# Small VectorE operands in PSUM, and the whole second matmul in native fp32

### Which function is being tuned?

```python
def _L0_attn_ref(x, W, b):
    ...
    def step(state, qkv_t):
        q, k, v = jnp.split(qkv_t, 3, axis=-1)
        s_new = state * gc + jnp.einsum('bch,bcm->bhm', k, v * gv)
        att = jnp.einsum('bch,bdh->bcd', q, k) * inv_sqrt_h * Dsub
        denom = jnp.maximum(jnp.abs(att.sum(axis=1)), 1.0)
        att = att / denom[:, None, :]
        out = jnp.einsum('bcd,bdh->bch', att, v) + jnp.einsum('bch,bhm->bcm', q, state) * gq
        return (s_new, out)
    ...

def _L0_ffn_ref(x, Wg, W1, b1, W2, b2):
    ...
    for i in range(K):
        w_in = x * top_p[..., i:i + 1]
        h = jax.nn.gelu(jnp.einsum('btd,edf->ebtf', w_in, W1) + b1[:, None, None, :], approximate=False)
        out = out + jnp.einsum('ebtf,efd->btd', h, W2) + b2_sum
    return out
```

### What does the change do?

All chunks of the second matmul use the native fp32 form; the split, its buffers and its semaphores are gone. The masked scores `att_in` stay in the PSUM bank they came from, and the small tiles `att_neg`, `att_den`, `att_rden`, `top_sum` and `top_rsum` lie in unused columns of the PSUM bank `odd`. The sum of the top two exponentials uses that the first is 1. `minus_shift` and `top_rel` are computed by GpSimd. The transpose of y into `even` waits for the first two tiles of the normalised attention.

```diff
-            def s_high(b, c):
...
-                act.wait_ge(s_ok, b * CHUNKS + (c + 1))
-                round_off(s_hi[:, n % SPLIT_BUFS, :], s[:, c % SBUFS, :], s_hi_ok)
...
-            def s_low(b, c):
-                n = SPLIT_CHUNKS.index(c)
-                low(s_lo[:, n % SPLIT_BUFS, :], s[:, c % SBUFS, :], s_hi[:, n % SPLIT_BUFS, :], s_hi_ok,
-                    b * len(SPLIT_CHUNKS) + (n + 1), s_lo_ok)
...
             def mix(b, par, c):
-                if c in SPLIT_CHUNKS:
-                    n = SPLIT_CHUNKS.index(c)
-                    te.wait_ge(s_lo_ok, b * len(SPLIT_CHUNKS) + (n + 1))
-                else:
-                    te.wait_ge(s_ok, b * CHUNKS + (c + 1))
+                te.wait_ge(s_ok, b * CHUNKS + (c + 1))
                 if c == 0 and not first(b, 2):
                     te.wait_ge(yT_ok, b - 1)
-                ends = dict(start=c == 0, stop=c == CHUNKS - 1)
-                if c in SPLIT_CHUNKS:
-                    mm = passes(acc[par][:], w2_hi[:, n, :], w2_lo[:, n, :], s_hi[:, n % SPLIT_BUFS, :],
-                                s_lo[:, n % SPLIT_BUFS, :], **ends)
-                else:
-                    mm = te.matmul(acc[par][:], w2_sb[:, c, :], s[:, c % SBUFS, :], **ends)
-                mm.then_inc(mixed, 1)
+                te.matmul(acc[par][:], w2_sb[:, c, :], s[:, c % SBUFS, :], start=c == 0, stop=c == CHUNKS - 1
+                          ).then_inc(mixed, 1)
...
+        att_neg, att_den, att_rden = (odd[:, SCORE_W + n * TILES:SCORE_W + (n + 1) * TILES] for n in range(3))
+        top_sum, top_rsum = (odd[:, n * TILES:(n + 1) * TILES] for n in (EXPERTS, EXPERTS + 1))
...
+                dve.tensor_tensor(att[:, r, :], bank[:, 0:SCORE_W], between[:], ALU.mult).then_inc(att_between, 1)
+                dve.wait_ge(att_between, a * SEQS + (r + 1))
                 for n in (2 * r, 2 * r + 1):
-                    dve.tensor_tensor_reduce(att_in[:, n, :], bank[:, diagonal(n)], within[:], 1.0, 0.0,
+                    dve.tensor_tensor_reduce(bank[:, diagonal(n)], bank[:, diagonal(n)], within[:], 1.0, 0.0,
                                              ALU.mult, ALU.add, att_sum[:, n:n + 1]).then_inc(att_in_ok, 1)
-                dve.tensor_tensor(att[:, r, :], bank[:, 0:SCORE_W], between[:], ALU.mult).then_inc(att_between, 1)
...
-                dve.scalar_tensor_tensor(out=att_abs[:], in0=att_sum[:], scalar=-1.0, in1=att_sum[:],
-                                         op0=ALU.mult, op1=ALU.max).then_inc(att_abs_ok, 1)
-                dve.wait_ge(att_abs_ok, a + 1)
-                dve.tensor_scalar(att_den[:], att_abs[:], 1.0, None, ALU.max).then_inc(att_den_ok, 1)
+                dve.tensor_scalar(att_neg, att_sum[:], -1.0, None, ALU.mult).then_inc(att_neg_ok, 1)
+                dve.wait_ge(att_neg_ok, a + 1)
+                dve.scalar_tensor_tensor(out=att_den, in0=att_sum[:], scalar=1.0, in1=att_neg,
+                                         op0=ALU.max, op1=ALU.max).then_inc(att_den_ok, 1)
...
-                    dve.scalar_tensor_tensor(out=here, in0=att_in[:, n, :], scalar=att_rden[:, n:n + 1], in1=here,
+                    here, inner = att[:, n // 2, diagonal(n)], (even, odd)[n // 2][:, diagonal(n)]
+                    dve.scalar_tensor_tensor(out=here, in0=inner, scalar=att_rden[:, n:n + 1], in1=here,
                                              op0=ALU.mult, op1=ALU.add).then_inc(att_ok, 1)
...
+            def shift_of(a):
+                pool.tensor_tensor(minus_mean[:], mean_var[:, :, 0], minus_one[:], ALU.mult).then_inc(minus_mean_ok, 1)
+                pool.wait_ge(minus_mean_ok, a + 1)
+                pool.wait_ge(rstd_ok, a + 1)
+                pool.tensor_tensor(minus_shift[:], minus_mean[:], rstd[:], ALU.mult).then_inc(shift_ok, 1)
...
+                pool.wait_ge(top_ok, a * TILES + TILES)
+                pool.tensor_tensor(top_rel[:], top[:, :, 1], top[:, :, 0], ALU.subtract).then_inc(top_rel_ok, 1)
                 pool.wait_ge(top_rel_ok, a + 1)
-                pool.tensor_tensor(top_exp[:], euler[:], top_rel[:], ALU.pow).then_inc(top_exp_ok, 1)
+                pool.tensor_tensor(top_exp[:, 1], euler[:], top_rel[:], ALU.pow).then_inc(top_exp_ok, 1)
...
-                dve.tensor_tensor(top_sum[:], top_exp[:, :, 0], top_exp[:, :, 1], ALU.add).then_inc(top_sum_ok, 1)
+                dve.tensor_scalar(top_sum, top_exp[:, 1], 1.0, None, ALU.add).then_inc(top_sum_ok, 1)
...
-                dve.tensor_tensor(gate[:], top_exp[:].rearrange("p t k -> p k t"),
-                                  top_rsum[:].rearrange("p (o t) -> p o t", o=1).broadcast_to([P, TOPK, TILES]),
+                dve.tensor_tensor(gate[:], top_exp[:],
+                                  top_rsum.rearrange("p (o t) -> p o t", o=1).broadcast_to([P, TOPK, TILES]),
                                   ALU.mult).then_inc(gate_ok, 1)
...
-                            y_turn(b - 1, att_between, a * SEQS + 1)
+                            y_turn(b - 1, att_ok, a * TILES + 2)
```

More of the change, by code:

```diff
@@ L56 @@
 SBUFS = 8
-SPLIT_CHUNKS = range(0, CHUNKS, 4)
-SPLIT_BUFS = 2
-HI_LAG, LO_LAG = 2, 4
 SCORE_W = 3 * P
 POOL_AT = {"ids": 1, "gather": (2, 4, 6, 8), "rstd": 12, "exp": 20}
-DVE_AT = {"att0": 5, "att1": 6, "att2": 7, "out": 10, "h_mid": 11, "stats": 12, "moments": 13, "shift": 15,
+DVE_AT = {"att0": 5, "att1": 6, "att2": 7, "out": 10, "h_mid": 11, "stats": 12, "moments": 13,
           "x_lo": 19, "top": 21, "gate": 23}
@@ L129, in build @@
         w2_sb = sb("w2_sb", [P, CHUNKS, D])
-        w2_hi = sb("w2_hi", [P, len(SPLIT_CHUNKS), D], F32R)
-        w2_lo = sb("w2_lo", [P, len(SPLIT_CHUNKS), D], F32R)
         wa = sb("wa", [P, 3 * D + EXPERTS])
@@ L141, in build @@
         minus_half = sb("minus_half", [P, tab_tiles])
+        minus_one = sb("minus_one", [P, TILES])
         warm = sb("warm", [P, TILES])
         eps = sb("eps", [P, tab_tiles])
-        euler = sb("euler", [P, TILES, TOPK])
+        euler = sb("euler", [P, TILES])
         tab_room = sb("tab_room", [P, tab_tiles * TAB_W])
@@ L163, in build @@
         rstd = sb("rstd", [P, TILES])
+        minus_mean = sb("minus_mean", [P, TILES])
         minus_shift = sb("minus_shift", [P, TILES])
@@ L167, in build @@
         kT = sb("kT", [P, BLK])
-        att_in = sb("att_in", [P, TILES, P])
         att = sb("att", [P, SEQS, SCORE_W])
         att_sum = sb("att_sum", [P, TILES])
-        att_abs = sb("att_abs", [P, TILES])
-        att_den = sb("att_den", [P, TILES])
-        att_rden = sb("att_rden", [P, TILES])
         h_mid = sb("h_mid", [P, 2, TILES, D])
@@ L178, in build @@
         top = sb("top", [P, TILES, 8])
[L179 to L182, removed]
+        top_rel = sb("top_rel", [P, TILES])
+        top_exp = sb("top_exp", [P, TOPK, TILES])
         gate = sb("gate", [P, TOPK, TILES])
@@ L195, in build @@
         s = tab_room[:, 0:SBUFS * BLK].rearrange("p (n t) -> p n t", n=SBUFS)
-        s_hi = sb("s_hi", [P, SPLIT_BUFS, BLK], F32R)
-        s_lo = sb("s_lo", [P, SPLIT_BUFS, BLK], F32R)
         z = [ctx.enter_context(nc.psum_tensor(f"z{i}", [P, BLK], F32)) for i in range(ZBUFS)]
@@ L222, in build @@
                              "row_xT_psum", "row_xT_ok", "v_psum", "v_ok"))
-        stats_ok, moments_ok, var_eps_ok, rstd_ok, shift_ok, normed = (
-            sem(n) for n in ("stats_ok", "moments_ok", "var_eps_ok", "rstd_ok", "shift_ok", "normed"))
+        stats_ok, moments_ok, var_eps_ok, rstd_ok, minus_mean_ok, shift_ok, normed = (
+            sem(n) for n in ("stats_ok", "moments_ok", "var_eps_ok", "rstd_ok", "minus_mean_ok", "shift_ok", "normed"))
         q_psum, q_ok, k_psum, k_ok = (sem(n) for n in ("q_psum", "q_ok", "k_psum", "k_ok"))
-        scores, att_in_ok, att_abs_ok, att_den_ok, att_rden_ok, att_between, att_ok = (
-            sem(n) for n in ("scores", "att_in_ok", "att_abs_ok", "att_den_ok", "att_rden_ok", "att_between", "att_ok"))
+        scores, att_in_ok, att_neg_ok, att_den_ok, att_rden_ok, att_between, att_ok = (
+            sem(n) for n in ("scores", "att_in_ok", "att_neg_ok", "att_den_ok", "att_rden_ok", "att_between", "att_ok"))
         attended, h_mid_ok = sem("attended"), sem("h_mid_ok")
@@ L236, in build @@
         z_ok, zs_ok, g_ok, s_ok = sem("z_ok"), sem("zs_ok"), sem("g_ok"), sem("s_ok")
-        w2_hi_ok, w2_lo_ok, s_hi_ok, s_lo_ok = sem("w2_hi_ok"), sem("w2_lo_ok"), sem("s_hi_ok"), sem("s_lo_ok")
         mixed, yT_ok, y_psum, o_ok, stored = (sem(n) for n in ("mixed", "yT_ok", "y_psum", "o_ok", "stored"))
@@ L359, in _ @@
             pool.memset(euler[:], float(np.e)).then_inc(pool_consts, 1)
-            pool.wait_ge(pool_consts, 3)
+            pool.memset(minus_one[:], -1.0).then_inc(pool_consts, 1)
+            pool.memset(top_exp[:, 0], 1.0).then_inc(pool_consts, 1)
+            pool.wait_ge(pool_consts, 5)
             pool.wait_ge(first_ids_in, 16)
@@ L374, in _ @@
             rstd_of(moments_ok, var_eps_ok, rstd_ok, 0)
+            shift_of(0)
```

(50 more changed lines are left out.)

### What does the profiler show before the change?

The page is one execution under the profiler, slowest core; times in us unless marked ns, Lnnn a source line. Parts: engine busy times, 40 slices in busy tenths (PEclk is TensorE's granted clock), DMA queues, the critical chain, the costliest instruction groups (busy, mean ns, idle before and its releaser), DMA issues.

```text
span 988.9 us, 13829 instructions
## 1 busy us (share of the span) xinstructions
PE 914.2 (92%) x3502; PEld 602.6 (61%) x3502; DVE 936.0 (95%) x1293; ACT 710.0 (72%) x820; POOL 789.5 (80%) x653
## 2 busy tenths in 40 slices
PE   6598999899998998989999898998999899899998
PEld 5365656566565665656566565665666566566664
DVE  4689999999999999999999999999999999999996
ACT  2466868586786867778586786867778586787885
POOL 3567978788887887978788887887878788886995
PEclk9989999999999999999999999999999999999999
DMA  8710110101011010100101011010100101000000
GB/s 234 151 43 1 43 32 22 54 23 32 22 33 42 21 53 0 47 27 21 53 21 32 21 33 41 21 53 1 52 21 21 53 21 34 19 21 12 22 12 11
DMA packets 29116, 36.60 MB, mean 37 GB/s; under 512 B 10349, under 2 KB 20593, under 8 KB 29090
## 3 DMA queue, kind: packets, MB, share of 16 engines
q1 hardware_dynamic: 24162, 20.30, 7.3%
q0 software_dynamic: 4928, 15.99, 6.0%
HBM read 29.47 MB, written 6.82 MB: 37 GB/s over the span
## 4 chain that ended last, share of the span: by engine, by line
DVE 38%; PE 31%; issue 17%; ACT 8%; DMA 3%; POOL 2%; DVEq 1%; ACTq 0%; POOLq 0%
DVE zs L633 23%; PE acc L841 12%; ACT g L439 5%; DVE s_lo L546 5%; PE z L746 4%; PE z L748 4%; PE z L747 4%; DMA w_raw<-gate_by_token 2%; DVE att_abs L564 1%; DVE att L574 1%; DVE stats L525 1%; ACT xn L414 1%; PE even L753 1%; PE acc L746 1%; DVE h_mid L581 1%
## 5 line engine op out<-in xcount | busy, mean ns | idle before, releaser
L348 POOL TENSOR_TENSOR tab_room<-g 128x512 f32<-128x512 f32 x512 | 665.7, 1319 | 130.1 <-ACT g L439 123.0
L439 ACT ACTIVATE g<-zs,cols 128x1024 f32<-128x1024 f32 x512 | 576.8, 1146 | 237.4 <-DVE zs L633 228.7
L633 DVE TENSOR_TENSOR zs<-z,w_raw 128x1024 f32<-128x1024 f32 x512 | 602.3, 1210 | 14.5 <-PE z L748 6.2
L841 PE MATMUL acc<-tab_room,w_sb 128*128 128x512 f32 x768 | 395.3, 597 | 0.0
L746 PE MATMUL z<-x_hi,w_hi 128*128 128x512 f32 x512 | 311.7, 609 | 18.1 <-DVE zs L633 17.2
L748 PE MATMUL z<-x_hi,w_lo 128*128 128x512 f32 x512 | 204.9, 400 | 0.0
L747 PE MATMUL z<-x_lo,w_hi 128*128 128x512 f32 x512 | 204.1, 399 | 0.0
L841 PEld LDWEIGHTS acc<-tab_room,w_sb 128*128 128x128 f32 x768 | 146.3, 191 | 35.8 <-issue 1.9
L746 PEld LDWEIGHTS z<-x_hi,w_hi 128*128 128x128 f32 x512 | 98.2, 192 | 105.7 <-DVE zs L633 66.1
L546 DVE TENSOR_TENSOR s_lo<-tab_room,s_hi 128x512 fp32r<-128x512 f32 x128 | 140.4, 1097 | 0.2 <-ACT s_hi L405 0.2
L747 PEld LDWEIGHTS z<-x_lo,w_hi 128*128 128x128 f32 x512 | 98.7, 193 | 55.7 <-issue 50.7
(11 more groups left out here) (108 smaller groups left out, 588.8 us busy)
## 6 DMA issues: line engine op xcount, KB each, us to landing
w_raw<-gate_by_token SPq DMA_DIRECT2D x15, 512.0 KB, 3.7
out_h<-w_raw SPq DMA_DIRECT2D x16, 256.0 KB, 3.5
row_q_k_v_by_id<-tab_room SPq DMA_DIRECT2D x5, 448.0 KB
w_raw<-in_L_ffn_W SPq DMA_DIRECT2D x1, 2048.0 KB, 8.5
rows<-row_q_k_v_by_id,ids_now POOLq DMA_INDIRECT x60, 3.5
tab_room<-in_L_tok_pe SPq DMA_DIRECT2D x2, 280.0 KB
row_q_k_v_by_id<-tab_room SPq DMA_DIRECT2D x5, 52.0 KB
gate_by_token<-gate_rows SPq DMA_DIRECT2D x15, 4.0 KB
```

Of the source, the lines that this page charges most:

```text
L348: pool.tensor_tensor(s[:, c % SBUFS, :], g[:, c % ZBUFS, 0, :], g[:, c % ZBUFS, 1, :], ALU.add).then_inc(s_ok, 1)
L439: act.activation(g[:, c % ZBUFS], zs[:, c % ZBUFS], ACT.Gelu, bias=b1_col[:, c:c + 1]).then_inc(g_ok, 1)
L633: dve.tensor_tensor(zs[:, c % ZBUFS], both, gate_all[:, par], ALU.mult).then_inc(zs_ok, 1)
L841: mm = te.matmul(acc[par][:], w2_sb[:, c, :], s[:, c % SBUFS, :], **ends)
```

### How long did it take before?

| what | before |
|---|---|
| device time, median of 3 (range) | 991.14 us (990.49 to 991.2) |
| the profiled execution: its time, its span | 990.74 us, 988.9 us |
| busy PE / DVE / ACT / POOL, share of the span | 92% / 95% / 72% / 80% |
| granted TensorE clock, mean, in parts of full speed | 0.985 |
| chain that ended last, by engine | DVE 38%, PE 31%, issue 17%, ACT 8% |
| DVE, 400 to 700 us, busy us: att_abs / gate / top_rel / top_sum / minus_shift | 10.5 / 4.9 / 4.0 / 4.0 / 2.7 |
| DVE, same stretch, mean of one att_in reduction, 128x128 from PSUM | 278 ns |
| POOL, same stretch: 165 additions into s, busy; idle ahead of them | 214.6 us; 40.8 us |
| PE, same stretch, idle ahead of the split mix; ahead of odd<-rows,att | 3.3 us; 3.1 us |

### Did it help?

The changed kernel is 5.4% faster.

What follows compares the result with a forecast made beforehand. VectorE bounds the kernel before, TensorE after: 21 us of TensorE idle less 7 us for native mixes saves 14 us per 300, 43 us over 16 blocks, taken as about 40. Forecast 951 us, 8 in 10 between 930 and 974.

Steps and rivals of the forecast that it cites:

- VectorE was the bound, not TensorE: Steady blocks before the change: VectorE hardly idles, a chunk takes 1.82 us and a block of 32 takes 58 us.
- The way to the slower side that the prediction named, 1,013 us: TensorE already the bound, its idle time stays from front-work order, native mixes add 22 us: 1,013 us; slower had 0.06.
- VectorE would need about 225 of 300 us: VectorE, 400 to 700 us: without low parts and with cheaper small instructions it needs about 225 of 300 us.
- the normalising of att: VectorE's normalising of att, read from PSUM, should fall from 0.78 to about 0.28 us each, 9 us less.
- TensorE becomes the bound, and native costs 0.17 us a chunk: TensorE after the change: 1.55 us a native chunk against 1.38 three-pass, 7 us on 41 chunks, 22 over 128.
- How much of TensorE's idle time goes: TensorE, 400 to 700 us: 21 us idle, most of it going, shrinks the stretch by 14 us; waits partly stay.
- modelled ends of matmuls: TensorE's idle time hidden behind modelled ends in the 300 us stretch, put at about 3 us.
- one sum (45 + 9 + 23 us of VectorE): VectorE's savings in 300 us: low parts 44.8, normalising of att 9, att_abs, top_rel, top_sum, gate and minus_shift some 23.

### Why was the prediction right, and where a term was off?

The prediction was 951 us, and 937.12 us was measured. The main cause: before, VectorE was the bound, the engine whose work sets the time of a block. It was busy 294.0 of 300 us, so nearly all of the 58.9 us of a block, while TensorE had about 53.9 us of work in it (55.30 us now, all of it busy, less 8 x 0.17 us for the native mixes). The change takes VectorE to about 45 us (244.4 of 300 us busy, times 55.3) and TensorE to 55.3 us, so the time of a block fell from VectorE's demand to TensorE's. Either part of the change alone brings VectorE down to TensorE's demand or below: the operand changes alone (small tiles to PSUM, two small computations to GpSimd, which no run takes apart; split mixes kept) gave 933.84 us, the native mixes alone (small operands left in SBUF) 938.52 us, both together 937.12 us.

- **VectorE was the bound, not TensorE.** Right. With every mix native in the kernel before, and the low parts still computed, TensorE had 22 us more to do and the time went from 989.89 to 992.26 us. The way to the slower side that the prediction named, 1,013 us, is thereby out.
- **VectorE would need about 225 of 300 us.** It needs 244.4, but for 174 chunks where the sum had 165: 1.40 us a chunk against 1.36. (Taken from the 294.0 us that VectorE was busy, and not from 300, the prediction's own sum would have been 217 us.) The savings themselves came as foreseen: the normalising of att fell by 8.4 us (14.5 to 6.1), where 9 were put, though one takes 0.35 us and not 0.28. The scalings account for about 4 of the 7 us between 1.36 and 1.40 us a chunk: 208.5 us for 174 of them, 193.9 us for 165 before. As VectorE is no longer the bound, a difference of this size hardly counts: with the low parts put back on it as work that nothing needs, VectorE was busy 293 us and the block took 55.46 us in place of 55.30 in the one trace there is; the median time was 944.07 us.
- **TensorE becomes the bound, and native costs 0.17 us a chunk.** Right: TensorE is busy 300.0 of 300 us, and a chunk takes 1.56 us on it where no front work stands in between, of which the native matmul is 0.86 us; three passes would be 0.69 us.
- **How much of TensorE's idle time goes: the term that was off.** The prediction counted 21 us of idle time in 300 and let some of it stay, for a gain of about 40 us; it was 53.7 us. TensorE's work of 53.9 us in a block of 58.86 us leaves 5.0 us, or 25 us in 300: recorded as idle were 18 us, so some 7 us lie hidden, most likely behind the modelled ends of matmuls, where 3 us were assumed. And none of it stayed: the profile after has no idle time of TensorE in the stretch. A count from starts to starts would have come closer than one from recorded idle time. The 14 blocks between the first and the last gate transpose gave 49.8 us. The two ends, which the prediction counted like any other block, gave 6.0 us ahead of the first and took 2.1 us behind the last; the 6.0 us have causes that it did not name.
- **The gain is not a sum of its parts.** The prediction gave the freed time as one sum (45 + 9 + 23 us of VectorE), of which only the first 18 us or so in 300 can matter before TensorE is the limit. The operand changes alone took off 56 us, the native mixes alone 51 us, and both together 54 us: with the operand changes in place the native mixes brought nothing more.

What holds a small VectorE instruction was seen, too: with the operand changes alone, a low part (two operands in SBUF) ended 0.54 us behind the end of the GpSimd addition that ran when it began, and low parts took 1.40 us in the mean, where the same subtraction with one operand in PSUM took 0.69 us. That made 43 low parts 13 us dearer in 300 us, and VectorE was busy 296.4 of them, as full as TensorE. That run took 933.84 us, 9 us more than had been worked out for it, and more of that lies at its start: the first gate transpose stood 6.6 us later than in the changed kernel.

### To carry to other kernels

Work out the demand of each engine per block, TensorE's from starts of matmuls in a stretch where nothing waits, and not from its busy share: the most that a relief of the first engine can bring to a block is the distance to the second. Two reliefs of the same engine don't add up once either alone goes past that distance, so try each alone; here the one that only takes code away, native mixes, is worth 51 us by itself. Where GpSimd runs all the time, give VectorE's instructions at most one operand in SBUF, and price those with two by GpSimd's instructions, not by their own size: att_abs, four elements in each partition, took 2.10 us in the kernel before and 1.38 us with the native mixes alone.

### What did the hardware show beyond expectation?

The price of a second operand in SBUF isn't fixed. With the operand changes alone other VectorE work went and GpSimd's additions stood closer (busy 267 of 300 us, 248 before); the low parts that were left grew from 1.09 to 1.40 us and took back part of what the change had freed. GpSimd's busy share alone doesn't set it: with the native mixes alone GpSimd was busy 256 us, and att_abs fell from 2.10 to 1.38 us. Nor does the hold end with one addition: in the kernel before, a low part that began at 72.62 us took 3.60 us and ended 0.56 us behind four additions that ran without a gap from 70.67 to 75.66 us.

The way to the first gate transpose differs between kernels by more than their work. It starts at 96.7, 97.3 and 96.7 us in the kernel before, with the operands alone and in the kernel before with native mixes, and at 90.7, 89.8 and 89.1 us in the changed kernel, with native mixes alone and in the changed kernel with the low parts kept. Two things go with it. The first is TensorE's waiting between 55 and 98 us: 5.8, 3.3 and 5.3 us in the three late traces, 0, 2.1 and 0.2 us in the others. Each of the late ones has a low part of 3.6 us at about 73 us, behind which TensorE waited 1.8 to 1.9 us; of the others only the last has low parts at all, and its longest took 1.97 us.

The second is the granted clock. Its mean over the span is 0.985, 0.988 and 0.988 in the late traces, and 0.992, 0.996 and 0.996 in the others. From 50 to 55 us it was 0.50 in the kernel before and 0.73 in the changed one, that is the lower of its two levels, 1.2 GHz, for all or part of the time. In the 5 us ahead TensorE had been busy 0.35 us in the kernel before and 2.23 us in the changed one; but in the changed kernel with the low parts kept it had been busy 1.35 us, and the clock was 1.00. With the operands alone the clock of this stretch was 0.73 as in the changed kernel, and the transpose came 6.6 us later, so this stretch of the clock does not explain the delay by itself. Which part of the change leads to the shorter start was not tried.
